# A decoder layer on one core: four output-projection heads moved into the last period of cross attention

### Which function is being tuned?

```python
x = x + attn(layernorm(x), ...)                 # 32 heads of 16
# cross attention: 32 query heads of 128, 4 key/value heads, 8 query heads to each
hidden = concatenate([ctx_4096, layernorm(x)], axis=1)        # 1556 keys
q, k, v = latents @ Wq, hidden @ Wk, hidden @ Wv
attn = softmax(einsum('bqhgd,bkhd->bhgqk', q, k) * scale)
out = einsum('bhgqk,bkhd->bqhgd', attn, v)
x = x + out.reshape(b, q_len, 32 * 128) @ Wo                  # output projection
x = x + ffn(layernorm(x), A, B, Wr)             # 64 experts of rank 16, top 16
```

### What does the change do?

A `Border` object is allocated ahead of cross attention. It owns all eight PSUM banks, shared by cross attention and the output stage, the semaphores of the head pipeline, and views of the context's tiles (`c_raw`, `c_hi`, `c_lo`) as two raw and four high and low buffers for a head of `w_o` and `oT`. Heads 0 and 1 are loaded in period 2 of the last sequence and split during period 3 (high parts on ScalarE after scores 6 and 8, all low parts on GpSimd). TensorE multiplies them into tiles 0 to 4 ahead of the last weighted values, and into tiles 5 and 6 when their banks come free. Heads 2 and 3 are split and multiplied behind the last values; heads 4 and 5 are loaded and split there. The output stage begins its loops at head 4. The experts' `eb` high and low tiles move into cross attention's `w_hi` and `w_lo`.

```diff
+class Border:
+    def __init__(self, m, split):
+        self.ps = m.ps("ps", [P, 8, BANK])
+        raw = split.c_raw[:].rearrange("p r c w -> p r (c w)")
+        hi, lo = (x[:].rearrange("p c w -> p (c w)") for x in (split.c_hi, split.c_lo))
+        one = D + NTOK
+        self.wr, self.orw = ([raw[:, k, a:b] for k in range(2)] for a, b in ((0, D), (D, one)))
+        self.wh, self.oh = ([hi[:, k * one + a:k * one + b] for k in range(4)] for a, b in ((0, D), (D, one)))
+        self.wl, self.ol = ([lo[:, k * one + a:k * one + b] for k in range(4)] for a, b in ((0, D), (D, one)))
...
+def early_slot(n):
+    return n if n < 4 else n % 2
...
 # cross attention, sync (period j of a sequence)
+                    if j == 2 and last:
+                        sp.wait_ge(c_lo, (NB - 1) * CX)
+                        sp.wait_ge(o_out[0], 16 * (NB * NJ // 2 - 1))
+                        for n in (0, 1):
+                            early_load(n)
+                        for n in (2, 3):
+                            early_load(n)
+            def early_load(n):
+                if n >= 2:
+                    sp.wait_ge(border.w_lo, n - 1)
+                    sp.wait_ge(border.o_lo, n - 1)
+                k = n % 2
+                sp.dma_start(border.wr[k], w_o[n]).then_inc(border.w_in[k], 16)
+                sp.dma_start(border.orw[k], oT_dram[:, n]).then_inc(border.w_in[k], 16)
...
             widen_inverse(LAST, 0)
+            for n in (4, 5):
+                early_load(n)
             store(LAST, 0)
 # gpsimd
+                    if j == NJ - 1 and last:
+                        for n in (0, 1):
+                            early_low_w(n)
+                            k = early_slot(n)
+                            pool.wait_ge(border.w_hi, 2 * n + 2)
+                            nc.gpsimd.tensor_tensor(border.ol[k], border.orw[n % 2], border.oh[k].bitcast(F32),
+                                                    ALU.subtract).then_inc(border.o_lo, 1)
...
             sequences(pool, run)
+            for n in range(2, 6):
+                early_low_w(n)
 # scalar
+            def early_high(n):
+                k = early_slot(n)
+                act.wait_ge(border.w_in[n % 2], 32 * (n // 2 + 1))
+                nc.scalar.activation(border.wh[k], border.wr[n % 2], ACT.Copy).then_inc(border.w_hi, 1)
+                nc.scalar.activation(border.oh[k], border.orw[n % 2], ACT.Copy).then_inc(border.w_hi, 1)
...
                     scores_out(unit, j, c)
+                    if j == NJ - 1 and last and c in (6, 8):
+                        early_high(c // 2 - 3)
...
             sequences(act, run)
+            for n in (2, 3):
+                early_high(n)
             for p in range(RING, NPAIRS):
                 high_weights(LAST, -1, p)
+            for n in (4, 5):
+                act.wait_ge(border.head_ok, n - 1)
+                early_high(n)
 # vector
             row_sum(LAST, 0)
+            early_low_o(2)
+            early_low_o(3)
             divide(LAST, 0)
+            early_low_o(4)
+            early_low_o(5)
 # tensor
+            pe.wait_ge(s_out, CHUNKS * NB)
+            for n in (0, 1):
+                early_head(n, range(NBANK))
             for c in range(NCH):
                 weighted(LAST, 0, c)
             turn_sum(LAST, 0)
+            pe.wait_ge(sub_ok, NPART * NJ * NB)
+            for n in (0, 1):
+                early_head(n, (NBANK,))
+            pe.wait_ge(rsum_ok, NJ * NB)
+            for n in (0, 1):
+                early_head(n, (NBANK + 1,)).then_inc(border.head_ok, 1)
+            for n in (2, 3):
+                early_head(n, range(NBANK + 2)).then_inc(border.head_ok, 1)
 # output stage
+        FIRST = 2
-            for k in range(2):
-                sp.dma_start(wr[:, k], w_o[k]).then_inc(w_in[k], 16)
-                sp.dma_start(orw[:, k], oT_dram[:, k]).then_inc(w_in[k], 16)
...
+            at = FIRST
             for n, (dst, src, arrived) in enumerate(parts):
-                with sp.Fori(2 * n, 2 * n + 2) as i:
+                with sp.Fori(at, max(2 * n + 2, at + 1)) as i:
                     heads(i)
+                at = max(2 * n + 2, at + 1)
                 sp.dma_start(dst, src).then_inc(arrived, 16)
...
-            head(0, 0, True)
-            head(0, 1, False)
-            with pe.Fori(1, NP - 1) as i:
+            with pe.Fori(FIRST, NP - 1) as i:
                 for k in range(2):
-                    head(i, k, False)
+                    head(i, k)
```

More of the change, by code:

```diff
@@ L778, in _ @@
                     tail_values(n - 7)
+class Border:
[7 more added lines that the diff above has]
+        self.wl, self.ol = ([lo[:, k * one + a:k * one + b] for k in range(4)] for a, b in ((0, D), (D, one)))
+        self.w_in = [m.sem(f"wo_in{k}") for k in range(2)]
+        self.w_hi, self.w_lo, self.o_lo, self.head_ok = (m.sem(n) for n in ("wo_hi", "wo_lo", "o_lo", "head"))
+def early_slot(n):
+    return n if n < 4 else n % 2
 NJ = KVH
@@ L807, in latest, with cross_attention @@
     return max(x for x in range(below) if x % step == residue)
-def cross_attention(nc, split, ident, ctx_dram, xn2T, q_dram, vt_dram, oT_dram, inv_dram):
+def cross_attention(nc, split, border, ident, ctx_dram, xn2T, q_dram, vt_dram, oT_dram, inv_dram, w_o):
     with ExitStack() as stack:
@@ L841, in cross_attention @@
         ost = m.sb("out_stage", [P, 2, NQ])
-        bank = m.ps("bank", [P, NBANK, BANK])
-        wide = m.ps("max_wide", [P, BANK])
-        acc = m.ps("out", [P, 2, BANK])
+        bank, wide, acc = border.ps[:, 0:NBANK], border.ps[:, NBANK], border.ps[:, NBANK + 1:NBANK + 3]
         idn_in = m.sem("ident_in")
@@ L987, in _, with early_low_w @@
             nc.gpsimd.memset(ptail[:].bitcast(F32), 0.0).then_inc(zero_ok, 1)
+            def early_low_w(n):
+                k = early_slot(n)
+                pool.wait_ge(border.w_hi, 2 * n + 1)
+                nc.gpsimd.tensor_tensor(border.wl[k], border.wr[n % 2], border.wh[k].bitcast(F32), ALU.subtract).then_inc(border.w_lo, 1)
             sequences(pool, run)
+            for n in range(2, 6):
+                early_low_w(n)
         @block.scalar
@@ L1206, in run, with early_low_o @@
                     period(unit, j, not (first and j == 0), not (last and j == NJ - 1))
+            def early_low_o(n):
+                k = early_slot(n)
+                dve.wait_ge(border.o_lo, n)
+                dve.wait_ge(border.w_hi, 2 * n + 2)
+                nc.vector.tensor_tensor(border.ol[k], border.orw[n % 2], border.oh[k].bitcast(F32), ALU.subtract).then_inc(border.o_lo, 1)
             for n in range(NK):
@@ L1336, in _, with early_head @@
                 run((b - 1, 1), b == 0, b == NB - 1)
+            def early_head(n, tiles):
+                k = early_slot(n)
+                pe.wait_ge(border.w_lo, n + 1)
+                pe.wait_ge(border.o_lo, n + 1)
+                for t in tiles:
+                    s = slice(t * P, (t + 1) * P)
+                    last = mm3(nc, border.ps[:, t], (border.oh[k][:, s], border.ol[k][:, s]), (border.wh[k], border.wl[k]), n == 0, False)
+                return last
+            for _ in range(2):
+                pe.nop().then_inc(border.head_ok, 1)
+            pe.wait_ge(s_out, CHUNKS * NB)
+            for n in (0, 1):
+                early_head(n, range(NBANK))
             for c in range(NCH):
@@ L1339, in _, with output_and_experts @@
             turn_sum(LAST, 0)
-def output_and_experts(nc, ident, x1, oT_dram, w_o, w_er, w_eb, out):
+            pe.wait_ge(sub_ok, NPART * NJ * NB)
[6 more added lines that the diff above has]
+                early_head(n, range(NBANK + 2)).then_inc(border.head_ok, 1)
+def output_and_experts(nc, split, border, ident, x1, oT_dram, w_o, w_er, w_eb, out):
     with ExitStack() as ctx:
@@ L1351, in output_and_experts @@
         LOOP = NP - 6
+        FIRST = 2
         idn = m.sb("ident", [P, P])
[L1353 to L1358, removed]
+        wr, wh, wl, orw, oh, ol = border.wr, border.wh, border.wl, border.orw, border.oh, border.ol
         er = m.sb("er_raw", [P, DC, NR])
@@ L1362, in output_and_experts @@
         eb = m.sb("eb_raw", [P, KC, D])
-        ebh = m.sb("eb_hi", [P, KC, D], F32R)
-        ebl = m.sb("eb_lo", [P, KC, D], F32R)
+        ebh, ebl = (w[:].rearrange("p k c d -> p (k c) d") for w in (split.w_hi, split.w_lo))
         x2 = m.sb("x2", [P, NTT, D])
@@ L1384, in output_and_experts @@
         res = m.sb("result", [P, D])
-        ps = m.ps("ps", [P, 8, BANK])
+        ps = border.ps
         x_in, e_in, x2_ok = (m.sem(n) for n in ("x1_in", "experts_in", "x2"))
-        w_in = [m.sem(f"wo_in{k}") for k in range(2)]
-        w_hi, w_lo, o_lo, head_ok, acc_ok = (m.sem(n) for n in ("wo_hi", "wo_lo", "o_lo", "head", "accumulated"))
+        w_in, w_hi, w_lo, o_lo, head_ok = border.w_in, border.w_hi, border.w_lo, border.o_lo, border.head_ok
+        acc_ok = m.sem("accumulated")
```

(36 more changed lines are left out.)

### What did one profiled run look like?

The page is one execution under the profiler, slowest core; times in us unless marked ns, Lnnn a source line. Parts: engine busy times, 40 slices in busy tenths (PEclk is TensorE's granted clock), DMA queues, the critical chain, the costliest instruction groups (busy, mean ns, idle before and its releaser), DMA issues. The chain is left out here.

```text
span 2890.7 us, 50230 instructions
## 1 busy us (share of the span) xinstructions
PE 2779.6 (96%) x16380; PEld 2556.1 (88%) x16380; DVE 2113.1 (73%) x2611; ACT 1684.8 (58%) x2581; POOL 1578.9 (55%) x1161
## 2 busy tenths in 40 slices
PE   8989989999999999999999999999999999987999
PEld 6769989999999999999999999999999999975877
DVE  4632358888888888888888888888888888883344
ACT  2322446666767676766676766666666667662321
POOL 1222325665757575757575757575756657552230
PEclk9989999999999999999999999999999999998999
DMA  2137621212222222212122222121312122114621
GB/s 78 49 112 269 223 74 31 68 41 58 50 52 55 53 50 50 49 50 49 50 49 50 52 53 57 42 75 25 78 31 68 34 64 49 31 23 148 207 79 48
DMA packets 296528, 200.38 MB, mean 69 GB/s; under 512 B 226828, under 2 KB 266348, under 8 KB 295292
## 3 DMA queue, kind: packets, MB, share of 16 engines
q1 hardware_dynamic: 281328, 161.94, 21.5%
q10 hardware_dynamic: 14172, 32.51, 3.0%
q0 software_dynamic: 816, 3.19, 0.3%
HBM read 143.48 MB, written 50.97 MB: 67 GB/s over the span
## 5 line engine op out<-in xcount | busy, mean ns | idle before, releaser
L971 POOL TENSOR_TENSOR ca_keysum<-ca_keysum,ca_weights 128x448 f32<-128x448 f32 (+1 forms) x704 | 1093.6, 1553 | 60.0 <-POOL ca_keysum L971 0.4
L1013 ACT ACTIVATE ca_weights<-ca_bank 128x448 f32<-128x448 f32 (+1 forms) x832 | 449.8, 541 | 261.4 <-PE ca_bank L88 237.8
L1143 DVE TENSOR_TENSOR ca_weights_lo<-ca_weights,ca_weights_hi 128x896 fp32r<-128x896 f32 x384 | 557.7, 1463 | 16.4 <-ACT ca_weights_hi L1031 15.7
L1111 DVE TENSOR_TENSOR ca_keymax<-ca_bank,ca_keymax 128x448 f32<-128x448 f32 (+1 forms) x704 | 437.3, 621 | 91.3 <-ACT ca_weights L1013 69.4
L1122 DVE TENSOR_TENSOR ca_weights<-ca_weights,ca_max_wide 128x1792 f32<-128x1792 f32 (+1 forms) x256 | 419.2, 1658 | 77.4 <-PE ca_max_wide L1291 77.4
L968 POOL TENSOR_TENSOR ca_keysum<-ca_weights 128x448 f32<-128x448 f32 x64 | 74.3, 1161 | 708.2 <-ACT ca_weights L1019 708.2
L86 PE MATMUL ca_bank<-split_w_hi,split_ctx_hi 128*128 128x256 f32 x1536 | 440.9, 287 | 4.1 <-DVE ca_keymax L1111 1.8
L88 PE MATMUL ca_bank<-split_w_hi,split_ctx_lo 128*128 128x256 f32 x1536 | 431.2, 281 | 0.0
L87 PE MATMUL ca_bank<-split_w_lo,split_ctx_hi 128*128 128x256 f32 x1536 | 430.1, 280 | 0.0
L1031 ACT ACTIVATE ca_weights_hi<-ca_weights 128x896 fp32r<-128x896 f32 x384 | 364.1, 948 | 59.0 <-PE ca_out L88 31.2
L1019 ACT ACTIVATE ca_weights<-ca_weights 128x1792 f32<-128x1792 f32 (+1 forms) x256 | 355.2, 1414 | 74.1 <-DVE ca_weights L1122 74.0
(11 more groups left out here) (177 smaller groups left out, 5262.4 us busy)
## 6 DMA issues: line engine op xcount, KB each, us to landing
split_ctx_raw<-ctx SPq DMA_DIRECT2D x45, 768.0 KB, 5.0
q<-qp_q_stage_hi ACTq DMA_DIRECT2D x32, 448.0 KB, 2.5
q<-qp_q_stage_lo ACTq DMA_DIRECT2D x32, 448.0 KB, 2.7
ca_q_hi<-q SPq DMA_DIRECT2D x64, 224.0 KB, 3.2
ca_q_lo<-q SPq DMA_DIRECT2D x64, 224.0 KB, 3.5
ca_inv_wide<-inv SPq DMA_DIRECT2D x64, 224.0 KB, 3.6
oT<-ca_out_stage SPq DMA_DIRECT2D x64, 224.0 KB, 2.8
oe_o_raw<-oT SPq DMA_DIRECT2D x32, 448.0 KB, 3.4
```

The costliest lines, as they stand in the source:

```text
L971: nc.gpsimd.tensor_tensor(su[0:w], su[0:w], pr[0:w, c], ALU.add).then_inc(sum_ok, 1)
L1013: nc.scalar.activation(pr[0:w, c], bank[0:w, c % NBANK, 0:NQ], ACT.Copy).then_inc(s_out, 1)
L1111: nc.vector.tensor_tensor(mx[0:w], bank[0:w, c % NBANK, 0:NQ], pr[0:w, 0] if c == 1 else mx[0:w], ALU.max).then_inc(max_ok, 1)
L1143: nc.vector.tensor_tensor(ptl[:, s], pr[:, c:c + 2], pth[:, s].bitcast(F32), ALU.subtract).then_inc(lo_ok, 1)
```

### How long did it take before?

| what | before |
|---|---|
| median of 3 runs | 2883.69 us (2882.39 to 2890.45) |
| profiled execution, time and span | 2892.47 us, 2890.7 us |
| TensorE matmul busy | 2779.6 us, 96% |
| VectorE busy | 2113.1 us, 73% |
| ScalarE busy | 1684.8 us, 58% |
| GpSimd busy | 1578.9 us, 55% |
| mean granted TensorE clock | 0.986 |

### What was predicted before the run?

Where the change acts, the kernel was taken as bound first by a chain of small dependent steps, then by TensorE. 2883.7 - 24.7 (gain at the border) + 1 (ScalarE copies) = 2860 us, range 2855 to 2867.

### Did it help?

Change in run time: -0.7%.

| what | before | after |
|---|---|---|
| median | 2883.79 us (2882.39 to 2890.45, 4 runs) | 2865.08 us (2862.46 to 2867.07, 4 runs) |
| profiled execution's span | 2890.7 us | 2863.5 us |
| mean granted TensorE clock | 0.986 | 0.993 |
| last maximum's reduction to the end of the span | 304.6 us | 289.5 us |
| last maximum's reduction to the stage's first projection matmul | 43.4 us (head 0) | 43.1 us (head 4) |

A forecast was written before the change was run, and what follows sets the result against it.

The forecast's parts named there:

- a gain of 24.7 us: At the border: head 4 starts near 2625 instead of about 2649.7 us, as heads 0 to 3 fill two gaps.
- The main cause: Around the last softmax and row sum: 84 matmuls of heads 0 to 3, 19 us, move into TensorE's two idle gaps.
- Thirty matmuls fit the first gap: Between last maximum and last weights: 30 matmuls, 6.8 us, fit TensorE's idle gap of 10.7 us.
- Head 4, the first one left to the output stage, starts near 2625 us: At the border: TensorE finishes near 2624, about when the store is through; some 0.8 us later head 4 starts.
- No slow first matmuls: At the output stage's start: about 1.3 us of slow first matmuls, 0.43 us pitch, counted only for the kernel before.
- 28 heads at 4.76 us each: Rest of the projection: 28 heads keep their pace, a matmul every 0.227 us, 21 to a head.
- 1 us for the 3.1 us of copies on ScalarE among the last scores: Last scores of cross attention: 3.1 us of added ScalarE copies, most expected hidden, 1 us counted as loss.
- The rival, heads starved by the expert loads: Rest of projection: closer expert loads starve 28 heads by 1.2 us each, 34 us, giving 2894; slower had chance 0.02.

The follow-up runs named there:

- the run whose wait was 1.44 us: Changed kernel, but the 30 matmuls of heads 0 and 1 come after the row sum's transposes, first gap left empty; 2875.74 us against 2889.89 for the kernel before.

### Why was the prediction right, and where it was off?

The forecast was 2860 us, from a gain of 24.7 us where cross attention ends and the output stage begins (the border), less 1 us for added copies; measured were 2865.08 us, 18.7 us faster than before. The way and the mechanism were right, several terms were mis-sized.

**The main cause** is the one forecast: TensorE multiplies heads 0 to 3 while the last softmax and the last row sum, division and store leave it idle. Its two long waits there shrank from 10.74 and 17.91 us to 2.88 and 4.43, 21.3 us less idle time. In both traces the output stage's first projection matmul comes 43 us after the last maximum (43.4 before, 43.1 after), but after the change four heads are already done by then, and the stage's projection, from its first matmul to its last residual sum, takes 142.9 us instead of 158.2. A run with operands ready at the border but no matmul moved gained only 4.6 us (ratio 0.9984, 0.997 to 0.9998) where the change has 0.993 (0.9913 to 0.9947). A run that moved the matmuls but left heads 4 and 5 unprepared kept 0.9959 (0.9945 to 0.9972), a gain of 11.9 us.

**Thirty matmuls fit the first gap, the wait for the last weights: right.** TensorE still waited 2.88 us for the weights, and the row sum came 0.4 us later than before at most (25.9 us after the maximum; 25.5 before).

**Head 4, the first one left to the output stage, starts near 2625 us on the clock of the trace before: the step that failed, by 4.1 us.** I let the stage end with TensorE (2624) and the store, and took the preparation of heads 4 and 5, their loads and split, as free. Head 4 started at 2629.1 on that clock. TensorE ended 12.8 us after the row sum, about as forecast (12.4), and then waited 4.43 us: the last low part of heads 4 and 5 ends 3 us after TensorE, and the next stage begins 0.9 us behind it. Two runs bear it out: without that preparation the next stage began 0.9 us after TensorE's end; with 6.9 us more matmuls ahead of the border, head 4 came only 3.6 us later. The loads are late because they are issued behind the row sum's trip through DRAM and then take 5.9 and 6.8 us to land, where their median is 3.6. Why they take so long is open; an earlier issue alone doesn't mend it, because in the run with buffers shifted by 64 bytes they were issued 1.4 us sooner after the row sum, and head 5's landed 12.5 us after it all the same.

**No slow first matmuls: wrong, by about 1.6 us.** I dropped the slow start of the kernel before because I saw no idle time ahead of head 4. After the 4.43 us without a matmul they started 0.43 us apart again, at the clock's lower level of 1.2 GHz, for 3 us. In the run whose wait was 1.44 us none was slow. A wait of 3.16 us before the last two heads, there in the trace before too, was followed by some 1.3 us of such loss after the change and by none before; that differs from trace to trace. At the first head after the border the changed kernel had nine slow matmuls and the one shifted by 64 bytes twelve. The Trainium skill, "TensorE: Matmul & The Clock Gate", Part 1: The HAM clock gate, calls the number of slow matmuls run-variable; these two traces agree.

**28 heads at 4.76 us each: wrong by 2.6 us.** From one matmul to the next it is 0.2311 us instead of 0.2267, and 28 x 21 matmuls are left. The kernel before with nothing but the buffers' new places shows the same 0.2311 us, so the place is the cause; that streamed and loaded operand share a tile, and the 64-byte offset of the low tile, were each tried and are not the reason. What is stays open.

**1 us for the 3.1 us of copies on ScalarE among the last scores: not there.** From the store of the period before to the last maximum it is 23.0 us in both traces.

**The rival, heads starved by the expert loads: did not come.** TensorE was busy 118.00 of 118.00 us from 2622 to 2740.

In sum: 24.7 forecast, less 4.1 for the border, 1.6 and 1.3 for the clock, 2.6 for the matmuls' distance, and 0.4 of a slightly longer end (from the last result to the end of the span) is 14.7; the traces show 15.2 from the last maximum on, and the medians 18.7 with an interval of 15 to 25. That 2865.08 us lies within the stated range of 2855 to 2867 owes something to luck: a gain of 15.2 us would have given 2868.6. What holds clear of the noise is the way and the cause.

### What carries over to other kernels?

Where one stage ends in a chain of small steps and the next begins with loads, give the busiest engine the next stage's work there; it cost 0.4 us here for 30 matmuls, because the added work ended before the chain did. Then look at what ends the stage now: a further preparation put there that ends after the busiest engine becomes the new wait. It can still pay, as the preparation of heads 4 and 5 did (head 4 came 4.1 us sooner than without it), but not in full. And when buffers move to other places, read the distance from start to start of the instructions that use them again.

### What did the hardware show that was not expected?

- A matmul of 512 columns takes 0.2267, 0.2311 or 0.2333 us from start to start according to where the buffers lie on chip, at a granted clock of 1.00 each time: the first in the kernel before, the second in the same kernel with only its buffers moved, the third in the changed kernel with only its high and low parts moved. The Trainium skill, "TensorE: Matmul & The Clock Gate", Part 1, "Wait — 56ns, not 53.3ns?", gives 426.7 ns at the lower and 215.7 ns at the higher level for 512 columns in a row: the first agrees with the 0.43 us here, the second is below all three, and here the measurement decides.
- All eight traces have the same wait of 3.16 or 3.17 us before the last two heads. Behind it three show no slow matmul (the kernel before, the same with its buffers moved, and the changed one without heads 4 and 5 prepared) and five show six to thirteen, at some 0.2 us each. So this place alone makes up to 2.6 us between two traces.
